# H of the later steps by four tiles per column tile, with plain transposes

## What was changed

In `h_later` the matmuls of 256 columns (8 tiles of samples) become two of 128 columns (4 tiles each). The first four tiles go to output partitions 0 to 63, the last four to 64 to 127, and all 20 blocks accumulate there. Each piece of weights `W0R[r, j]` is loaded for both halves. H then lies as in step 0, with two tiles in one slice of 128 partitions: four slices in place of eight. So it is turned by four transposes against the identity, `h_transposes(n)`, in place of eight matmuls against the stacked identities. ScalarE's two evacuations of H have 256 columns each in place of 512, and add the whole bias in place of half of it. The two copies of the turned H keep their 256 columns.

```diff
             def h_later(n):
 ...
                     for j in range(PART_COLUMNS * part, PART_COLUMNS * (part + 1)):
-                        out = slice(C * (j % 2), C * (j % 2) + C)
-                        for q in range(Q):
-                            r = slice(32 * q, 32 * q + 32)
-                            last = mm(H_LATER[out, q], W0R[r, j, :],
-                                      pt_later(n)[r, j].rearrange("p t r -> p (t r)"),
-                                      start=(j < 2), stop=(j >= COLUMNS - 2), tile_position=(32 * q, out.start))
+                        for quad in range(QUADS):
+                            for q in range(Q):
+                                r = slice(32 * q, 32 * q + 32)
+                                last = mm(H_LATER[C * quad:C * quad + C, q], W0R[r, j, :],
+                                          pt_later(n)[r, j, 4 * quad:4 * quad + 4].rearrange("p t r -> p (t r)"),
+                                          start=(j == 0), stop=(j == COLUMNS - 1), tile_position=(32 * q, C * quad))
                 last.then_inc(h_ready, 1)

-            def h_transposes():
-
-                pe.wait_ge(h_evac, 1)
+            def h_transposes(n):
+
                 for half in range(2):
+                    pe.wait_ge(h_evac, 2 * n + half if n else 1)
                     for i in range(2):
                         last = nc.tensor.transpose(HT_BANKS[half][:, i].rearrange("p q o -> p (q o)"),
                                                    H_sb[:, 2 * half + i, :], ident[:, :])
                     last.then_inc(h_tr, 1)
-            def h_turned(n):
-
-                pe.wait_ge(two_eyes_ready, 1)
-                for half in range(2):
-                    pe.wait_ge(h_evac, 2 * n + half)
-                    for i in range(4):
-                        last = mm(HT_LATER[half][:, i], H_sb[:, 4 * half + i, :], two_eyes[:, :], start=True, stop=True)
-                    last.then_inc(h_tr, 1)
 ...
-                g2_matmuls(n - 1, 0, 4)
-                h_turned(n)
+                g2_matmuls(n - 1, 0, 4)
+                h_transposes(n)
                 g2_matmuls(n - 1, 4, 6)
 ...
             def h_later_copy(n):
                 act.wait_ge(h_ready, n + 1)
                 for half in range(2):
-                    tiles = slice(4 * half, 4 * half + 4)
-                    nc.scalar.activation(H_sb[:, tiles, :].rearrange("p t (q r) -> p q t r", q=Q),
-                                         H_LATER[:, :, P * half:P * half + P].rearrange("p q (t r) -> p q t r", t=4),
-                                         ACT.Identity, bias=half_b0[:, 0:1]).then_inc(h_evac, 1)
+                    nc.scalar.activation(H_sb[:, 2 * half:2 * half + 2, :].rearrange("p t (q r) -> p q t r", q=Q),
+                                         H_LATER[:, :, 64 * half:64 * half + 64].rearrange("p q (t r) -> p q t r", t=2),
+                                         ACT.Identity, bias=small[:, B0:B0 + 1]).then_inc(h_evac, 1)
```

More of the change, by code:

```diff
@@ L113, in dlrm_tower @@
         PT = PT_flat[:, 0, :].rearrange("p (c t k) -> p c t k", c=CHUNKS, t=TILES)
[L114 to L117, removed]
+        H_sb = sb("H_sb", [P, 4, P])
+        H_T = sb("H_T", [P, 4, QUADS, C])
         T_flat = sb("T_sb", [P, SLOTS * DUO])
@@ L133, in dlrm_tower @@
         zb64 = sb("zb64", [P, 3])
-        half_b0 = sb("half_b0", [P, 1])
         W1d = sb("W1d", [P, NF, C])
@@ L189, in dlrm_tower @@
         HT_BANKS = [psum[:, bank, 0:2 * P].rearrange("p (t q o) -> p t q o", t=2, q=QUADS) for bank in (3, 2)]
-        HT_LATER = [psum[:, bank, 0:4 * C].rearrange("p (t o) -> p t o", o=C) for bank in (3, 2)]
-        H_LATER = psum[:, 4:4 + Q, 0:TILES * 32]
+        H_LATER = psum[:, 4:4 + Q, 0:4 * 32]
         FOLDED = psum[:, 2:4, 0:CHUNKS * LATER * TILES]
@@ L393, in t_matmuls @@
                         r = slice(C * h, C * h + C)
-                        weights = H_T_later[r, t, :] if n else H_T[r, t % 4, t // 4, :]
+                        weights = H_T[r, t % 4, t // 4, :]
                         out = t_bank(t)[:, h]
@@ L487, in _ @@
             h_matmuls(4)
-            h_transposes()
+            h_transposes(0)
             t_matmuls(0)
@@ L494, in _ @@
             g2_matmuls(0, 0, 4)
-            h_turned(1)
+            h_transposes(1)
             g2_matmuls(0, 4, 6)
@@ L601, in h_copy, with ht_copy @@
                 act.wait_ge(h_ready, 1)
-                nc.scalar.activation(H_sb[:, 0:4, :].rearrange("p t k -> p (t k)"), H_BANK, ACT.Identity,
+                nc.scalar.activation(H_sb[:, :, :].rearrange("p t k -> p (t k)"), H_BANK, ACT.Identity,
                                      bias=small[:, B0:B0 + 1]).then_inc(h_evac, 1)
-            def ht_copy():
+            def ht_copy(n):
                 for half in range(2):
-                    act.wait_ge(h_tr, half + 1)
+                    act.wait_ge(h_tr, 2 * n + half + 1)
                     copy(H_T[:, 2 * half:2 * half + 2], HT_BANKS[half]).then_inc(ht_ready, 1)
@@ L661, in _ @@
             h_copy()
-            ht_copy()
+            ht_copy(0)
             t_copies(0)
@@ L670, in _ @@
                 h_later_copy(n)
-                ht_later_copy(n)
+                ht_copy(n)
                 t_copies(n)
@@ L717, in _ @@
             dve.wait_ge(small_in, 16)
-            nc.vector.tensor_scalar_mul(half_b0[:, :], small[:, B0:B0 + 1], 0.5)
             nc.vector.tensor_scalar_mul(zb64[:, :], small[:, ZB0:ZB0 + 3], float(K)).then_inc(zb_ready, 1)
```

## The computation

```python
h = inp                                   # (b, 32 fields, 64)
for i, (W, b) in enumerate(zip(Ws, bs)):  # three layers
    Wr = W.reshape(O, Hj, nf)
    nxt = jnp.einsum('bjk,bzk,ojz->bok', h, inp, Wr) + b[None, :, None]
    if i != n_layers - 1:
        h, o = (nxt[:, :O // 2], nxt[:, O // 2:])
    else:
        o = nxt
    outs.append(o)
out = jnp.concatenate(outs, axis=1)
return jnp.sum(out, axis=2)
```

## Baseline

| | before |
|---|---|
| device time, median of 3 runs (lowest to highest) | 121.04 us (120.06 to 121.45) |
| the profiled execution | 120.24 us |
| its span, slowest core | 118.4 us (cores: 113.9 to 118.4) |
| TensorE matmuls busy | 107.6 us (91%), 1691 records |
| TensorE weight loads busy | 70.7 us (60%) |
| VectorE busy | 70.3 us (59%) |
| ScalarE busy | 46.3 us (39%) |
| share of TensorE in the chain that ended last | 80% |
| share of L369 (`h_later`) and L380 (`h_turned`) in that chain | 13% and 5% |

### Its profile

How to read it: one execution, slowest core, us unless ns; L and a number is a source line. 1 busy time by engine, 2 the same in 40 slices (tenths; PEclk the granted TensorE clock), 3 DMA queues, 4 the chain that set the end, 5 groups by cost and what they waited for, 6 DMA issues and landing times.

```text
span 118.4 us, 3717 instructions; the slowest of 8 cores (113.9 to 118.4 us)
## 1 busy us (share of the span) xinstructions
PE 107.6 (91%) x1691; PEld 70.7 (60%) x1691; DVE 70.3 (59%) x108; ACT 46.3 (39%) x86; POOL 23.1 (20%) x31
## 2 busy tenths in 40 slices
PE   5996759869479999999999999999999999999793
PEld 2353434343158585568857557875856766988691
DVE  1239959999999999988999999920000000001011
ACT  4035434449520425757042575204266651001121
POOL 0777844614540000004300000200000020000000
PEclk9999999999958999999999999999999999999995
DMA  1501212631440111332011235230000000000000
GB/s 28 123 22 33 48 40 63 96 101 41 82 122 7 44 50 43 92 92 45 6 53 44 70 95 161 94 53 0 0 6 0 6 0 0 6 0 6 0 0 0
DMA packets 6033, 5.24 MB, mean 44 GB/s; under 512 B 1778, under 2 KB 5490, under 8 KB 6018
## 3 DMA queue, kind: packets, MB, share of 16 engines
q1 hardware_dynamic: 5506, 4.49, 14.1%
q0 software_dynamic: 512, 0.53, 3.5%
HBM read 5.01 MB, written 0.00 MB: 42 GB/s over the span
## 4 chain that ended last, share of the span: by engine, by line
PE 80%; POOL 6%; issue 5%; DMA 4%; ACT 2%; DVE 1%; DVEq 0%; ACTq 0%
PE psum L422 17%; PE psum L369 13%; PE psum L398 11%; PE psum L447 11%; POOL E L276 6%; PE psum L380 5%; PE psum L396 5%; PE psum L341 3%; DMA E<-table,row_ids 3%; PE psum L333 2%; PE psum L430 2%; PE psum L572 2%; PE psum L538 2%; PE psum L559 2%; DMA lookup<-ids_and_starts 1%
## 5 line engine op out<-in xcount | busy, mean ns | idle before, releaser
L726 DVE TENSOR_TENSOR products<-X 128x512 f32<-128x512 f32 (+1 forms) x64 | 27.7, 497 | 4.2 <-ACT X L585 2.3
L223 ACT COPY T_sb<-psum 128x704 f32<-128x704 f32 x32 | 22.4, 777 | 12.6 <-PE psum L398 11.9
L422 PE MATMUL psum<-T_sb,W1d 128*64 128x256 f32 (+3 forms) x256 | 21.8, 307 | 0.0
L396 PE MATMUL psum<-products,H_T 64*64 64x336 f32 x128 | 20.2, 446 | 0.6 <-ACT H_T L608 0.6
L398 PE MATMUL psum<-products,H_T 64*64 64x336 f32 x128 | 20.3, 446 | 0.0
L276 POOL DMA_INDIRECT E<-table,row_ids x16 | 16.7, 1042 | 15.5 <-ACT T_sb L223 6.1
L784 DVE TENSOR_TENSOR G_sb<-psum,G_part 128x128 f32<-128x128 f32 x2 | 0.5, 286 | 31.0 <-ACT G_part L633 31.0
L422 PEld LDWEIGHTS psum<-T_sb,W1d 128*64 128x64 f32 x256 | 14.0, 136 | 7.0 <-issue 4.3
L752 DVE STREAM_TRANSPOSE PT<-products 128x1280 f32<-128x1280 f32 x12 | 17.7, 1490 | 0.0
L369 PE MATMUL psum<-PT,W0R 32*64 32x256 f32 x480 | 15.3, 408 | 2.3 <-issue 2.3
L776 DVE TENSOR_REDUCE sums_later<-PT 128x40 f32<-128x1280 f32 x12 | 16.8, 1464 | 0.0
(11 more groups left out here) (73 smaller groups left out, 83.5 us busy)
## 6 DMA issues: line engine op xcount, KB each, us to landing
W1d<-w1d SPq DMA_DIRECT2D x8, 128.0 KB
W2c<-w2c SPq DMA_DIRECT2D x8, 128.0 KB, 2.5
W1h<-w1h SPq DMA_DIRECT2D x4, 128.0 KB, 2.4
Wt<-wt SPq DMA_DIRECT2D x4, 128.0 KB, 2.4
E<-table,row_ids POOLq DMA_INDIRECT x16, 3.2
Wt_z<-wt_z SPq DMA_DIRECT2D x1, 256.0 KB, 2.7
W0T<-w_pairs SPq DMA_DIRECT2D x1, 160.0 KB
W_swapped<-w_swapped SPq DMA_DIRECT2D x1, 160.0 KB
```

The lines of the kernel that those rows point to most:

```text
L223: return copy(T_slots[:, :, first:first + 2], t_bank(t).rearrange("p h c -> p c h"))
L396: mm(out[0:C, HF:SLOTS], weights, products[r, n % 2, t, CROSSES:PRODUCTS], start=True, stop=True, tile_position=(C * h, 0))
L422: last = mm(whole[C * v:C * v + C, smp * 4 * a:], W1d[:, HF * v + k, :], T[:, row + 4 * a:row + HF, :], start=(k == 0), stop=(k == HF - 1) ...
L726: return tt(out, x[:, :, z0:z0 + nz].unsqueeze(3).broadcast_to(shape), x[:, :, y0:y0 + ny].unsqueeze(2).broadcast_to(shape), ALU.mult)
```

## Forecast, written ahead of the run

TensorE was taken to bound the kernel where the change acts: 0.5 us added less 1.39 us removed gave -0.9 us a step, -2.7 us in all, less a little for doubt: 118.6 us, between 116.9 and 121.2.

## On the chip

New time over old: 1.047, so slower.

The changed kernel takes 127.53 us (median of 4 runs, lowest 126.12), the kernel before 120.86 us beside it. The ratio is 1.047, with a 95% interval of 1.035 to 1.060. The highest run, 137.11 us, had two cores of one die at a granted clock of 0.83 to 0.84; the ratio leaves out it and the run of 128.12 us.

The account below looks back on a forecast made before the run.

Parts of the forecast that it names:

- TensorE's stretch sets the end: From the first to the last later step, waits run through TensorE's matmuls without a gap; its changes count three times.
- plain transposes save 1.39 us a step: In turning H, four transposes of 0.135 us make 0.54 us in place of 1.93, so 1.39 us go.
- short records cost 4.65 to 5.15 us a step in `h_later`: In `h_later`, forty 128-column records in a row on each part, taken as 5.0 us for 4.50, add 0.5 us a step.
- it is the part and not the issue that paces them: In `h_later`, the array part paces short records: 64-column ones took 76 ns a part on two parts, 78 on four.
- the other side: Issue paces `h_later`: 320 records at 24 ns need 7.8 us, +1.9 us a step, 126.7 us; chance of over 1% slower 0.13.

## Afterwards

### Why the prediction was wrong

The prediction said 118.6 us, and the kernel took 127.5. Main cause: twice the matmuls in `h_later` use up TensorE's instructions faster than they arrive, and TensorE pauses in the middle of it. In the chain that ended last, on the slowest core, the pauses sum to 0.30 + 1.51 + 1.92 us in the first later step, 0.32 + 1.37 in the second and 0.39 + 2.18 in the third, 8.0 us, where the kernel before had none inside `h_later` on that core. The last two of each step lie 256 instructions apart. With the columns of each matmul doubled and the number of instructions kept, they shrank to 0.1 us.

- **That TensorE's stretch sets the end: right.** In the changed kernel the chain runs through TensorE in all three later steps, and nothing else took it over.
- **That plain transposes save 1.39 us a step: right in mechanism, 0.05 us too high.** The turning went from 1.93 to 0.59 us. With the turning and its evacuations changed alone, in a kernel that leaves out half of each H, the kernel took 117.0 us against 121.6 us (lowest 116.6 against 118.9 us).
- **That short records cost 4.65 to 5.15 us a step in `h_later`, taken as 5.0: too low by 0.4 us.** The 320 records took 5.38 us beside the pauses in the second step, where the clock stood at 1.00, which is 16.8 ns each, or 134 ns for each of the 40 on one part. So the added streaming is 0.9 us a step, not 0.5. That alone would have left the kernel faster: 0.9 - 1.34 = -0.4 us a step.
- **"So it is the part and not the issue that paces them": the step that failed.** It put the time in which new instructions arrive at nothing. It was concluded from runs of 16 or 32 records, as short as 0.6 us. Such a run shows how fast TensorE takes instructions that are already there, and that reading held, at 16.8 ns. It can't show for how long they last. A stretch of 320 records at this pace needs a new block of about 256 instructions every 2.1 us, and the next block began 3.45 to 4.27 us after the last: about 1.1 us until its packet on the instruction queue started, 0.9 to 1.7 us for the packet, and 1.4 us from its end until the instructions ran. The Trainium skill, page "Runtime: NRT & Kernel Launch", section "Instruction fetch mechanics", says that the program is fetched in blocks of 16 KiB or 256 instructions while the current one runs, and that crossing a block boundary is mostly hidden. The first part agrees with this trace (0.28 MB in 17 packets is 16.5 KB each, and 128 records with their weight loads lie between two pauses); the second held for the slowest core of the kernel before, which has no pause inside `h_later`, but not here, where a crossing cost up to 2.2 us.
- **That the other side would be a pace of 24 ns a record, 126.7 us: near the time, but by another way.** Over the first of the blocks the records kept 16 to 17 ns; the average of `h_later`, 7.08 us / 320 = 22 ns in the second step, is that pace plus pauses.
- **The clock was left out.** After the longest pause of the slowest core the granted clock fell from 1.00 to 0.50, and 104 records took 3.11 us that take 1.81 us at full clock; in the first later step the 16 records of the second layer's matmuls right behind `h_later`, soon after a pause of 1.92 us, took 3.15 us in place of 1.88. Together that is 2.6 us, but the kernel before had lost 1.6 us to its own clock fall in its first `h_later` (6.15 us, at a mean clock of 0.73, for 4.50), so the change adds about 1 us of it. The clock isn't the main cause: on core 5 of the changed kernel it stood at 1.00 throughout and its span was 120.3 us, above every core of the kernel before (113.9 to 118.4 us).

The sum of the slowest core, from the two traces: `h_later` +3.77, +2.58 and +4.79 us (9.92, 7.08 and 9.29 us for 6.15, 4.50 and 4.50), the matmuls right behind it +1.4, 0 and +0.2 us by the clock, the turning 3 x -1.34, and the first `h_later` began 1.7 us earlier in this execution: +7.0 us, where the spans differ by 6.6 us.

What stays open: what fills the 1.1 us ahead of a packet and the 1.4 us behind it, why some packets take 0.9 us and others 1.7 us or more, and what the pause of 0.30 us was, no run here shows; nor was it tried whether another place of the block boundaries changes it.

### What to carry to other kernels

Count instructions, not only columns: on TensorE a long run of short matmuls, each with its weight load, is limited here to about 256 instructions in 3.5 to 4.3 us (3.3 to 4.4 us over all cores of both kernels), some 27 to 33 ns a matmul record, whatever the array could do. Cutting 256 columns in two took a stretch from just at that limit (28 ns a record) to far beyond it (16.8 ns). Where such a run can't be avoided, put matmuls of many columns between its parts: with 1.8 us of them in the middle of each run of 320 records, and nothing else changed, the kernel went from 127.5 to 122.8 us. That doesn't make the cut pay; the kernel before took 121.6 us beside it.

### What the runs showed of the hardware

- TensorE can stand still for 2.2 us in the midst of a run of ready matmuls, with every other engine idle. The profile calls it "issue". Its marks: it stands at the same record of the program on every core that has it, the next one 128 matmul records (256 instructions) on, and it ends 1.2 to 1.5 us behind the end of a 16 KB packet of the instruction queue.
- On the slowest core that packet starts 1.0 to 1.3 us after TensorE went on from a pause and takes 0.9 to 1.7 us; the length of the pause follows it (1.37 us with a packet of 0.9 us, 2.18 us with one of 1.7 us). The DMA columns of a profile count it where it starts, so that they read 0.00 while it is still under way.
- The limit is on time and not on the work: 320 records of twice the columns took 8.82 us without a pause in two of three steps (10.2 us with 0.1 us of pauses in the first), and 320 of half of them 7.08 to 9.92 us with pauses.
- A pause of this kind is paid twice where the granted clock falls behind it: 1.3 us for the records after the pause of 2.18 us. It doesn't always fall; behind the pauses of 0.32 and 1.37 us in the second later step it stayed at 1.00, and on another core behind one of 1.92 us too.
